# Vector work cut in pieces, a third tile list and earlier gathers in a fused attention and mixture-of-experts kernel

**Profile.** One profiled execution on the slowest core, in us unless ns is written; L12 is line 12 of the kernel. 1 busy time (PEld: TensorE's weight loads), 2 busy tenths in 40 slices (PEclk: granted clock), 3 DMA queues, 4 the chain that ended last, 5 costly groups with the idle time before them and its releaser, 6 DMA issues.

```text
span 573.9 us, 9069 instructions
## 1 busy us (share of the span) xinstructions
PE 473.8 (83%) x2730; PEld 222.5 (39%) x2730; DVE 385.9 (67%) x859; ACT 260.6 (45%) x323; POOL 226.1 (39%) x186
## 2 busy tenths in 40 slices
PE   3678998679977778887869587589799999999992
PEld 1312223122323222333213131256466666666661
DVE  8798787677786878778875661085756666555661
ACT  2205676675774774765573667233122222222220
POOL 6311343243221445402253222314764765555533
PEclk9955999889987899978897699699999999999997
DMA  8423122340224241223230200222434544333422
GB/s 267 116 73 88 37 93 65 124 125 17 82 78 139 63 105 37 66 74 101 65 94 9 72 4 2 47 87 45 54 35 43 76 63 69 56 56 57 59 35 29
DMA packets 33693, 40.23 MB, mean 70 GB/s; under 512 B 12624, under 2 KB 25744, under 8 KB 33648
## 3 DMA queue, kind: packets, MB, share of 16 engines
q0 software_dynamic: 12544, 24.95, 20.9%
q1 hardware_dynamic: 21104, 14.71, 10.0%
HBM read 23.25 MB, written 10.02 MB: 58 GB/s over the span
## 4 chain that ended last, share of the span: by engine, by line
PE 44%; DVE 22%; issue 12%; DMA 12%; POOL 3%; SPq 2%; ACT 2%; POOLq 1%; ACTq 0%; DVEq 0%
DVE mx L932 9%; PE PV L1142 8%; DMA out<-E,filled 6%; PE WB L1056 6%; PE WB L1071 5%; PE WB L1092 3%; PE SC L1025 3%; PE SC L1027 3%; PE SC L1026 3%; PE SC L1128 2%; SPq L376 2%; PE WB L1063 2%; DMA QS<-nat 2%; DMA entry_by_slot<-entry,slot 2%; DVE xn L751 2%
## 5 line engine op out<-in xcount | busy, mean ns | idle before, releaser
L932 DVE TENSOR_REDUCE mx<-WB 128x1 f32<-128x512 f32 x256 | 160.5, 682 | 37.4 <-PE WB L1071 36.8
L663 ACT ACTIVATE E<-SC 128x1024 f32<-128x1024 f32 x128 | 126.4, 1025 | 77.0 <-PE SC L1128 75.8
L501 POOL TENSOR_TENSOR WE<-stage,WE 128x1024 f16<-128x1024 f32 x24 | 51.1, 2128 | 179.2 <-ACT stage L635 179.2
L1071 PE MATMUL WB<-KS,QS 64*128 64x512 f16 x256 | 79.8, 436 | 32.9 <-DVE mx L932 16.1
L576 POOL DMA_INDIRECT out<-E,filled x39 | 61.8, 1585 | 71.5 <-ACT E L694 59.1
L1142 PE MATMUL PV<-E,V 128*17 128x512 f32 x512 | 75.8, 667 | 1.2 <-ACT E L663 0.8
L687 ACT ACTIVATE E<-SC 128x512 f32<-128x512 f32 x39 | 23.3, 598 | 99.3 <-PE SC L1027 99.3
L1071 PEld LDWEIGHTS WB<-KS,QS 64*128 64x128 f16 x256 | 18.0, 95 | 126.8 <-DVE mx L932 70.3
L983 DVE CAST nat<-WB 128x256 f16<-128x256 f32 x39 | 16.6, 424 | 73.0 <-PE WB L1173 72.9
L1025 PE MATMUL SC<-WE,nat 128*128 x156 | 60.7, 389 | 5.7 <-DVE nat L985 5.2
L1027 PE MATMUL SC<-WE,nat 128*128 x156 | 60.9, 390 | 0.0
(11 more groups left out here) (147 smaller groups left out, 726.4 us busy)
## 6 DMA issues: line engine op xcount, KB each, us to landing
stage<-in_w POOLq DMA_DIRECT2D x16, 512.0 KB, 4.2
stage<-in_wo POOLq DMA_DIRECT2D x8, 512.0 KB, 4.3
KS<-nat SPq DMA_DIRECT2D x96, 32.0 KB, 2.0
QS<-nat SPq DMA_DIRECT2D x96, 32.0 KB, 2.3
c<-in_ctxT POOLq DMA_DIRECT2D x4, 512.0 KB, 5.2
out<-X SPq DMA_DIRECT2D x4, 512.0 KB, 3.2
rows_by_token<-xn SPq DMA_DIRECT2D x4, 512.0 KB, 3.1
X<-in_x SPq DMA_DIRECT2D x1, 1536.0 KB, 10.8
```

The source lines that it names most:

```text
L501: nc.gpsimd.tensor_tensor(WE[:, e, 2 * m + 1, :], part_stage(n), WE[:, e, 2 * m, :], ALU.subtract).then_inc(s_wsplit, 1)
L663: nc.scalar.activation(E[:, n % 4, :, :], SC[:, n % 2, :, :], ACT.Exp, scale=SCORE_SCALE).then_inc(s_exp, 1)
L932: last = nc.vector.reduce_max(mx[:, g % 2, tt, (j % 2) * 2 + j // 2:(j % 2) * 2 + j // 2 + 1], src, AX_X)
L1071: last = nc.tensor.matmul(dst, QS[head, pair, P * tt:P * (tt + 1)], KS[head, pair, :], start=True, stop=True)
```

**Timings so far.**

- median of 3 runs: 580.66 us (574.72 to 587.62)
- profiled execution, its own time: 575.69 us
- its span: 573.9 us
- TensorE products (PE): 473.8 us busy, 83%
- VectorE (DVE): 385.9 us, 67%
- ScalarE (ACT): 260.6 us, 45%
- GpSimd (POOL): 226.1 us, 39%
- granted TensorE clock, mean: 0.914 of full speed

**Task.**

```python
x = x + tanh(g_xattn) * xattn(layernorm(x), ctx)     # softmax attention, biases, output projection
y = layernorm(x)
logits = y @ gate_kernel                             # 8 experts
w, idx = top_k(logits, 2); p = softmax(w)
mid = silu(y @ w0[e]) * (y @ w1[e])                  # 256 -> 512
x = x + tanh(g_ffn) * sum_over_two(p * (mid @ wo[e]))
```

**Modification.**

- Vector runs are cut: normalising in two halves, statistics in row sums and variances, the choice of experts in reading, best two, marking and weighing, the numbering of slots in reading ranks and numbering. Each piece is placed by slot numbers of its own; the first normalising of batches 2 and 3 moves ahead by about a slot.
- Three tile lists (0 to 7 after batch 1, 8 to 15 after batch 2, 16 to 38 at the end), each in three steps. The last is spread over tiles 8 to 10 instead of standing in one run after tile 5.
- Gathered rows get memory of their own (the stage of the expert weights, which is free by then). Four gathers are issued ahead of the placing of batch 2's entries.
- Batch 2's units after attention come later (rank at slot 58.8 instead of 55.3); the last batch's row maxima follow the spacing of the others (to slot 56.5 instead of 53); stacks of keys and queries are queued earlier.
- The three units that stood between attention and the first tile move behind tiles 0 and 1, and the last batch's routing is spread to tile 7.

```diff
-    FIRST = 16
+    BEGIN, FIRST = 8, 16
+    LISTS = ((0, BEGIN), (BEGIN, FIRST), (FIRST, NT))
...
-        xg = Ef[:, 0:1024].rearrange("p (b d) -> p b d", b=NX)
+        xg = stage[:, 0:2, :, :].rearrange("p a k n -> p (a k) n")
...
-            return SLOTS * (b + 1) + (1.5 if b == B - 2 else 2 if b == B - 1 else 4.8)
+            return SLOTS * (b + 1) + (2.8 if b == B - 2 else 2 if b == B - 1 else 4.8)
         def projected_slot(b):
-            return turned_slot(b) + (1 if b >= B - 2 else 1.7)
+            return turned_slot(b) + (1 if b == B - 1 else 1.7)
         def input_slot(b):
-            return projected_slot(b) + (2.5 if b >= B - 2 else 3.4)
+            return projected_slot(b) + (2.5 if b == B - 1 else 3.2)
         def gate_slot(b):
-            return input_slot(b) + (1.2 if b >= B - 2 else 2)
+            return input_slot(b) + (1.2 if b == B - 1 else 1.6)
         def rank_slot(b):
-            return gate_slot(b) + (1.1 if b >= B - 2 else 1.5)
+            return gate_slot(b) + (1.1 if b == B - 1 else 1.5)
...
-            if q >= NG * (B - 1):
-                first = NG * TT * (B - 1) - 8.5 + 3.4 * (q - NG * (B - 1))
-                return first, first + 3.3
...
-        LISTED = 5
-        after_tile = {-1: order[LATE:LATE + 3], 0: order[LATE + 3:LATE + 5], 2: order[LATE + 5:LATE + 7],
-                      3: order[LATE + 7:LATE + 8], 4: order[LATE + 8:]}
+        LISTED = 8
+        late = order[LATE:]
+        after_tile = {0: late[0:1], 1: late[1:3], 2: late[3:4], 3: late[4:5], 5: late[5:7], 6: late[7:8], 7: late[8:]}
...
             def first_entries(b, g):
-                sp.wait_ge(s_idput, 16 * 2 * TT * (B - 1))
+                sp.wait_ge(s_idput[0], 16 * 2 * TT)
+                sp.wait_ge(s_idput[1], 16 * 2 * TT)
                 sp.wait_ge(s_tiles, 1)
-                for i in range(FIRST):
+                for i in range(BEGIN):
+                    load_entries(i, i % NL)
+            def next_entries(b, g):
+                sp.wait_ge(s_idput[2], 16 * 2 * TT)
+                sp.wait_ge(s_tiles, 2)
+                for i in range(BEGIN, FIRST):
...
-                    when = TT * q - (11.95 if g == NG - 1 else 11.4 if b == B - 1 and g == 2 else 10.8) if b else g - NG - 2 + (g >= 2)
+                    when = TT * q - (12.7 if g else 10.8) if b else g - NG - 2 + (g >= 2)
...
+            jobs.append((rank_slot(1) + 8.2, 4, first_entries, B - 1, 0))
+            jobs.append((rank_slot(B - 2) + 4, 4, next_entries, B - 1, 0))
...
+                if n == 2 * TT * (B - 2):
+                    for lane in range(NL):
+                        pool.wait_ge(s_ids[lane], 16 * (BEGIN // NL))
                 place_choice(t, k)
+            def gather(i):
+                pool.wait_ge(s_ids[i % NL], 16 * (i // NL + 1))
+                if i >= NX:
+                    pool.wait_ge(s_tx, i - NX + 1)
+                pool.indirect_dma_start(xg[:, i % NX, :], None, (rows_d[0:KNOWN - S, :] if i < BEGIN else rows_d[0:KNOWN, :] if i < FIRST else rows_d[:, :]), bass.IndirectOffsetOnAxis(
+                    filled[:, i, 0:1].bitcast(U32), 0)).then_inc(s_xg[i % NX], 16)
+            def first_gathers(count):
+                pool.wait_ge(s_rows, 16 * 2)
+                for i in range(count):
+                    gather(i)
...
+            jobs.append((rank_slot(1) + 10, 4, first_gathers, NX))
...
-            pool.wait_ge(s_pv, B * SLOTS)
-            pool.wait_ge(s_tiles, 1)
-            PLACE = 10
+            pool.wait_ge(s_tiles, 2)
+            PLACE = 11
             LAG = NX + 2
-            for i in range(NT + LAG):
+            for i in range(NX, NT + LAG):
...
-            norms = {int(projected_slot(b) + 1.5): b for b in range(B - 1)}
-            choices = {int(rank_slot(b)): b for b in range(B - 1)}
+            norms = {int(projected_slot(b) + 1.3): b for b in range(B - 1)}
+            choices = {int(gate_slot(b) + 0.7): b for b in range(B - 1)}
...
-            copy_units(after_tile[-1])
...
+                if i == 4:
+                    second_norm(B - 1)
+                if i == 7:
+                    choice_exp(B - 1)
...
-            def stats(lo, hi, ready):
+            def row_sums(lo, hi):
                 for t in range(lo, hi):
                     last = nc.vector.bn_stats(st6[:, t, :], X[:, t, :])
                 step(last)
+            def variances(lo, hi, ready):
                 for t in range(lo, hi):
                     last = nc.vector.bn_aggr(mv[:, t, :], st6[:, t, :])
                 step(last)
                 nc.vector.tensor_scalar(nw[:, 0, lo:hi], mv[:, lo:hi, 1], EPS, None, ALU.add).then_inc(ready, 1)
+            def stats(lo, hi, ready):
+                row_sums(lo, hi)
+                variances(lo, hi, ready)
...
-            def normalise(b, ready):
+            def normalise(b, ready, half):
                 if ready is s_xn2:
-                    dve.wait_ge(s_fill, number["xt", min(b + 2, B - 1), 1] + 1)
                     stored = b
+                    if not half:
+                        dve.wait_ge(s_fill, number["xt", min(b + 2, B - 1), 1] + 1)
                 else:
-                    if b:
+                    stored = b - 2
+                    if b and not half:
                         dve.wait_ge(s_fill, number["xt", b - 1, 1] + 1)
-                    stored = b - 2
-                if stored > 0:
+                if not half and stored > 0:
                     dve.wait_ge(s_fill, number["xt2", stored - 1, 1] + 1)
                     dve.wait_ge(s_rows, 16 * stored)
-                for t in range(TT):
+                for t in range(2 * half, 2 * half + 2):
...
-            def choose(b, src, n):
+            def take_logits(b, src):
+                if b:
+                    dve.wait_ge(s_both, b)
+                return nc.vector.tensor_copy(lg[:, :, :].rearrange("p t e -> p (t e)"), src[:, 0:TT * NE])
+            def best_two(b):
+                emptied(dve, "gate", b)
                 if b:
                     dve.wait_ge(s_share, b)
-                    dve.wait_ge(s_slot, b)
-                step(nc.vector.tensor_copy(lg[:, :, :].rearrange("p t e -> p (t e)"), src[:, 0:TT * NE]))
                 for t in range(TT):
                     last = nc.vector.max(m8[:, t, :], lg[:, t, :])
                 step(last)
                 nc.vector.tensor_tensor(gap[:, :], m8[:, :, 1], m8[:, :, 0], ALU.subtract).then_inc(s_gap, 1)
+            def choose(b):
...
+            def take_ranks(b, src):
+                if b:
+                    dve.wait_ge(s_slot, b)
                 ranks = src[:, 0:TT * NE].rearrange("p (t e) -> p t e", t=TT)
                 step(nc.vector.tensor_tensor(slot_of[:, :, :], ranks, next_slot[:, :].rearrange(
                     "p (a e) -> p a e", a=1).broadcast_to([P, TT, NE]), ALU.add))
+                return nc.vector.tensor_tensor(next_slot[:, :], src[:, TT * NE:TT * NE + NE], next_slot[:, :], ALU.add)
+            def number_slots(b):
...
+            def count_tiles(k):
+                first, final = k == 0, k == len(LISTS) - 1
...
-            def second_normalise(b):
-                inverse_deviation(TT * b, TT * (b + 1), s_sqrt2, b + 1)
-                normalise(b, s_xn2)
...
+                if n == unit_after(prepared(1) - 0.25):
+                    inverse_deviation(TT, TILES, s_sqrt, 2)
                 for b1 in range(1, B):
-                    if n == unit_after(prepared(b1) + 0.1):
-                        if b1 == 1:
-                            inverse_deviation(TT, TILES, s_sqrt, 2)
-                        normalise(b1, s_xn)
+                    for half in range(2):
+                        if n == unit_after(prepared(b1) - (0.1 if b1 == 1 else 1.2) + (0.2 if b1 == 1 else 0.5) * half):
+                            normalise(b1, s_xn, half)
                 for b1 in range(B - 1):
-                    if n == unit_after(input_slot(b1) - 0.7):
-                        second_normalise(b1)
+                    if n == unit_after(projected_slot(b1) + 0.75):
+                        variances(TT * b1, TT * (b1 + 1), s_stats2)
+                    if n == unit_after(input_slot(b1) - 1.1):
+                        inverse_deviation(TT * b1, TT * (b1 + 1), s_sqrt2, b1 + 1)
+                    for half in range(2):
+                        if n == unit_after(input_slot(b1) - 0.8 + 0.4 * half):
+                            normalise(b1, s_xn2, half)
+                    if n == unit_after(gate_slot(b1) + 0.2):
+                        best_two(b1)
+                    if n == unit_after(gate_slot(b1) + 0.6):
+                        choose(b1)
+                    if n == unit_after(rank_slot(b1) - 0.1):
+                        weigh_choices(b1)
...
-                if kind == "wo" and u[2] == 1:
+                if kind == "wo":
                     emptied(dve, *u)
-                    stats(TT * b, TT * (b + 1), s_stats2)
-                if u == ("rank", B - 2):
```

(135 more changed lines are left out.)

9 lines of the change are left out of this document (2 added, 7 removed).

**Effect.** Run time went down by 6.0%.

The changed kernel takes 544.0 us (median of 4 runs, 542.19 to 544.22), the kernel before 577.69 us (573.83 to 587.62): ratio 0.9396, 95% interval 0.9346 to 0.9447.

A forecast was written before the change was run, and what follows sets the result against it. The sum rested on the handover from attention to the expert tiles and VectorE's long runs in attention, which stop TensorE's products: 6.8 + 6 + 3 + 2.5 - 3 = 15.3 us gained, so 565 us, range 553 to 578.

The forecast's parts named there:

- Attention, forecast as 6 us: In attention: TensorE waits less for normalised rows and stacked queries, less added order waits; 6 us net.
- 6 from normalising: In attention: normalising about one slot earlier and in halves takes 6 of 8.0 + 4.5 us TensorE waited for normalised rows.
- 3 from stacks: In attention: stacks issued one to two slots earlier take 3 of the 8.1 us TensorE waited for stacked queries.
- less 3 for more waits: Across the cut vector runs: more pieces mean more order waits, a loss of 3 us.
- Handover, forecast as 9.3 us: Between attention and first expert tile: early list and gathers remove about 9.3 of 11.1 us; net gain about 6.8 us.
- Expert tiles, forecast as no change: In the expert tiles: time lost to moved units and time won on the tile split about cancel.
- 2.6 us given back by the units moved between the tiles: Between expert tiles: three units moved there cost TensorE 1.9 us of turning and some 0.7 us of waiting.
- 2.5 won by the cut last list: In the expert tiles: cutting the rest's list in three wins 2.5 of 5.2 us waited for the tile split.
- Row maxima, counted as nothing: At attention's lighter end: the last batch's row maxima reach 3.5 slots further, at no cost.
- The rival, VectorE parked at ScalarE's results: In attention: pieces park VectorE until ScalarE's root or exponential is there; 20 us lost, about 585 us; slower given 0.11.

**Why the forecast of 15 us fell short of 33.**

**The main cause.** About 34 us came from two stages, less 2 us given back in the expert tiles. (1) The handover from attention to the expert tiles became 12.2 us shorter (16.4 to 4.2), because the first tile's rows are now gathered, into a buffer of their own, before attention ends. With only the first four gathers held until attention's end, behind the eight entry stores of batch 2, the stage was back at 16.5 us and the kernel took 552.5 instead of 544.0 us. (2) Attention became 22 us shorter, because TensorE stands less for stacked queries and behind long runs of VectorE: of ten pauses of over 2 us there (2.3 to 4.5 us each) one was left, of 6.1 us. No single part did it. At attention's end, putting one part back cost 8.2 us for the earlier stacks (550.1 us in all), 8.2 for batch 2's later units (551.3) and 11.2 for the cut vector runs (549.4, the profiled run being the longest of its kernel), but 1.3 for the early normalising (545.5) and nothing for the last batch's row maxima. All five put back together cost 28.5 us there, which is more than the 22 gained: in that run attention ends 6.8 us later than in the kernel before, with the third list, the early loads and the early gathers still in it; which of these costs the 6.8 us is not shown.

**Attention, forecast as 6 us (6 from normalising, 3 from stacks, less 3 for more waits), measured 22.** This is the step that failed, and it failed in four ways.

- Batch 2's later units and the cut of the routing runs were put at nothing, without a reason. Putting them back cost 7.3 and 5.4 us of time. Both count in good part through the tile lists: the second list, with the weighing and numbering ahead of it, stopped TensorE for 6.47 us among the last row maxima when it stood at batch 2's old slots; the first, in one run, for 5.28 us.
- The 3 us for stacks were too small. The measured price is 6 to 7 us: 6.1 with them put back, 7.3 with them alone in the kernel before. Here the wait in the list was worth about its length: 7.9 us of it came back in the one run, 5.7 went in the other.
- The 6 us for normalising were not borne out. With the first normalising late again 8.0 us of waits were back, and the time rose by 1.5 us, within noise; other waits of TensorE shrank instead (row maxima from 21.0 to 17.1 us). A wait in the list is not a gain in time while the next one stands ready behind it. The second normalising was counted with its wait of 4.5 us, while two more waits behind it (3.4 and 3.0 us) stood in the list under the bank that VectorE emptied next; what it is worth alone was not measured.
- The sum was made only of TensorE's idle time, which fell by 11.7 us; the same products were also busy for 10.3 us less. After a pause the clock can fall: with the vector runs whole, TensorE stood for 5.28 us at the first list and then worked for 8 us at a mean clock of 0.60, at first at 0.50, the lower of the two levels (1.2 GHz). The Trainium skill, "TensorE: Matmul & The Clock Gate", section "HAM oscillation — how this bites in real kernels", says that pauses in TensorE's work bring the clock down in the middle of a kernel; the trace agrees, with 0.60 here, and with a mean of 0.69 over the 16.4 us of the old handover. But that the clock made attention shorter is not shown. Four products of no use in place of one wait held it at 1.0 instead of 0.72, and the time fell by 1.2 us, within noise; two executions of the changed kernel took 543.9 us at a mean clock of 0.933 and 544.2 at 0.950; and with the last batch's row maxima dense TensorE was idle for 6.7 us less and busy for 6.7 more, in an attention of the same 232 us.

**Handover, forecast as 9.3 us, measured 12.2.** The mechanism was right: the first expert product came 11.1 us after the last weighted values and now comes 1.4 us after, which is 9.7 (the forecast's own numbers, 11.1 less 1.7 for turning and splitting, give 9.4). The missing 2.5 us are the clock, and here its price is plain, since the other engines have little to do in that gap (VectorE 1.5 us and ScalarE 3.1 us of the old 16.4): the first tile's twelve products followed each other in 0.43 us behind the old pause and in 0.22 us now.

**Expert tiles, forecast as no change (2.6 us given back by the units moved between the tiles, 2.5 won by the cut last list), measured 2.2 longer.** The waits for the tile split fell by 3.5 us (5.2 to 1.7), more than forecast. What was not foreseen is a new wait of 3.2 us for gathered rows, 2.84 of it for a gather issued between the last batch's entry stores.

**Row maxima, counted as nothing, may be a loss of 3 us.** With their old dense spacing the kernel takes 540.9 us against 544.0, though the intervals of the two ratios overlap. The early entry loads occupy SyncE for 8.56 us, and the placing of one group's maxima behind them kept TensorE waiting for 6.1 us, which was not foreseen. That wait is not where the 3 us lie: with the dense spacing it is gone, yet attention ends only 0.4 us earlier, and 2.9 us are won in the expert tiles, where the wait for gathered rows is gone. The cause of that stays open.

**The rival, VectorE parked at ScalarE's results, did not come.** Its price would have been 20 us; the trace of the changed kernel shows no such wait of VectorE in attention among its largest. The reverse is there: ScalarE waits 7.4 us in three places for variances from VectorE, a wait that it did not have before.

**What to carry to other kernels.**

In a kernel of coupled engines, read a change by the length of the stage and not by one engine's idle or busy time: 6.7 us went from idle to busy time of the matrix engine here, and the stage stayed as long. Look at the granted clock behind a pause, and take its fall for a loss only where nothing else can fill the time, as at the handover (2.5 us). Of waits for different sources, one may be worth about its whole length (stacks: 8.1 us listed, 6 to 7 gained) and another almost nothing (normalising: 8.0 listed, 1.5 gained), so undo each alone before crediting it, and look at what the releaser was busy with before, since a wait may stand under another name. An early start must also be checked for what it puts ahead of others in the same in-order queue: gathers ahead of stores gained 8.5 us, entry loads ahead of row maxima made a wait of 6.1 us, which cost attention no time that shows.

**What was not expected of the hardware.**

A row gather issued right behind eight entry stores of the same queue landed 9.11 us after its issue, one issued when all such stores had landed 2.78 us. In the changed kernel a gather issued 0.5 us behind the last of eight stores landed after 5.9 us, and one between the last batch's stores after 9.8. The Trainium skill, "DMA: Bandwidth & Descriptors", section "Two DMAs through the same engine are not ordered", says that within one queue of one DMA engine descriptors start in order but are pipelined; the longer landings are in line with that, but no trace here shows when a descriptor starts. The eight stores are small (128 entries of 8 bytes each), yet in the kernel before the last of them took 10.15 us from its issue to landing.

A VectorE operation on 1x8 numbers, 0.16 us elsewhere, took 2.06 us where a GpSimd product had begun 0.08 us before it, and ended with that product; with all five parts put back another one on 128x8 numbers took 2.03 us in the same way.
